# The split of the q and k weights on GpSimd, in three pieces over three attention units, and the norming of the second batch's x three units later

**Profile.** The page is one execution under the profiler, slowest core; times in us unless marked ns, Lnnn a source line. Parts: engine busy times, 40 slices in busy tenths (PEclk is TensorE's granted clock), DMA queues, the critical chain, the costliest instruction groups (busy, mean ns, idle before and its releaser), DMA issues. The chain is left out here.

```text
span 3371.3 us, 51692 instructions
## 1 busy us (share of the span) xinstructions
PE 3274.8 (97%) x18998; PEld 2070.7 (61%) x18998; DVE 2559.8 (76%) x3135; ACT 2143.8 (64%) x2835; POOL 805.5 (24%) x732
## 2 busy tenths in 40 slices
PE   6999999999999999999999999999999979999999
PEld 3555555555555555555555555554588867777787
DVE  6788888888888888888888888887533365664675
ACT  5677777777777777777777777776222224562564
POOL 1222222222222222222222222221111112341333
PEclk8999999999999999999999999999999989999999
DMA  2000000000000000000000000000100001112110
GB/s 84 6 2 1 2 2 1 2 1 2 2 1 2 1 2 2 1 2 1 2 2 1 2 1 2 1 1 13 63 26 25 13 0 45 32 26 63 26 40 37
DMA packets 33542, 45.13 MB, mean 13 GB/s; under 512 B 12320, under 2 KB 25120, under 8 KB 32160
## 3 DMA queue, kind: packets, MB, share of 16 engines
q1 hardware_dynamic: 33312, 42.00, 4.4%
HBM read 24.82 MB, written 4.59 MB: 9 GB/s over the span
## 5 line engine op out<-in xcount | busy, mean ns | idle before, releaser
L773 DVE SCALAR_TENSOR_TENSOR h1l<-p,h1h 128x1024 fp32r<-128x1024 f32 x1024 | 1205.9, 1219 | 268.5 <-ACT h1h L702 268.0
L702 ACT ACTIVATE h1h<-p 128x1024 fp32r<-128x1024 f32 x1024 | 995.0, 1024 | 495.3 <-PE p L608 495.1
L854 POOL TENSOR_TENSOR xr<-col_x,col_y 128x512 bf16<-128x512 bf16 x512 | 533.2, 1042 | 1775.5 <-PE p L608 1702.8
L620 PE MATMUL ring<-h1h,w2h 128*128 128x512 f32 x2048 | 862.0, 421 | 0.3 <-ACT h L708 0.3
L622 PE MATMUL ring<-h1h,w2l 128*128 128x512 f32 x2048 | 801.8, 391 | 0.0
L621 PE MATMUL ring<-h1l,w2h 128*128 128x512 f32 x2048 | 800.8, 391 | 0.0
L781 DVE TENSOR_SCALAR h<-ring,small 128x512 f32<-128x512 f32 x1024 | 718.5, 743 | 28.0 <-PE ring L622 28.0
L708 ACT ACTIVATE h<-ring,small 128x512 f32<-128x512 f32 x1024 | 704.1, 689 | 20.9 <-PE ring L622 18.0
L620 PEld LDWEIGHTS ring<-h1h,w2h 128*128 128x128 f32 x2048 | 384.1, 188 | 493.1 <-issue 428.3
L632 PE MATMUL sim<-h,small 128*32 128x512 f32 x4096 | 545.5, 605 | 0.0
L622 PEld LDWEIGHTS ring<-h1h,w2l 128*128 128x128 f32 x2048 | 384.9, 188 | 88.6
(11 more groups left out here) (206 smaller groups left out, 2908.5 us busy)
## 6 DMA issues: line engine op xcount, KB each, us to landing
raw<-in_w SPq DMA_DIRECT2D x16, 512.0 KB, 4.5
xs<-in_x SPq DMA_DIRECT2D x4, 1024.0 KB, 9.1
ao<-in_qkw SPq DMA_DIRECT2D x16, 256.0 KB, 4.5
qhl_r<-qlo SPq DMA_DIRECT2D x16, 256.0 KB, 4.0
khh<-khh SPq DMA_DIRECT2D x16, 256.0 KB, 4.9
kll<-kll SPq DMA_DIRECT2D x16, 256.0 KB, 5.1
out<-xs SPq DMA_DIRECT2D x16, 256.0 KB, 2.0
ow<-in_ow SPq DMA_DIRECT2D x1, 1024.0 KB, 14.4
```

What stands on the lines that cost most here:

```text
L620: nc.tensor.matmul(o, w2h[:, :], h1h[:, u, cols], start=True, stop=False)
L702: nc.scalar.activation(h1h[:, 2 * (s % 2) + jb, :], p1[:, jb, :], ACT.Relu).then_inc(hi_done, 1)
L773: nc.vector.scalar_tensor_tensor(out=h1l[:, u, :], in0=p1[:, jb, :], scalar=0.0, in1=h1h[:, u, :].bitcast(fp32), op0=ALU.max, op1=ALU.subt ...
L854: nc.gpsimd.tensor_tensor(xr[:, s % 2, :, :], col_x[:, r % 2, m, :][:, None, :].to_broadcast([P, HH // 2, WW]), col_y[:, r % 2, m, :][:, : ...
```

**Starting point.**

| what | value |
|---|---|
| time, median of 3 runs | 3372.76 us (3371.51 to 3372.94) |
| profiled execution, own time | 3373.06 us |
| its span | 3371.3 us |
| TensorE busy | 3274.8 us (97%) |
| VectorE busy | 2559.8 us (76%) |
| ScalarE busy | 2143.8 us (64%) |
| GpSimd busy | 805.5 us (24%) |
| TensorE busy, 2820 to 3055 us (units of the first batch) | 222.70 of 235 us |
| TensorE busy, 3090 to 3345 us (units of the second batch) | 244.69 of 255 us |

**Task.**

```python
xg = xf.reshape(b, N_GROUPS, c // N_GROUPS, T)
xn = (xg - mean) * jax.lax.rsqrt(var + EPS)
xn = xn.reshape(b, c, T) * gn_w[None, :, None] + gn_b[None, :, None]
qkv = jnp.einsum('oc,bct->bot', qkv_w, xn) + qkv_b[None, :, None]
q, k, v = jnp.split(qkv.reshape(b * N_HEADS, 3 * ch, T), 3, axis=1)
weight = jax.nn.softmax(jnp.einsum('bct,bcs->bts', q * scale, k * scale), axis=-1)
a = jnp.einsum('bts,bcs->bct', weight, v).reshape(b, c, T)
hout = jnp.einsum('oc,bct->bot', proj_w, a) + proj_b[None, :, None]
return (xn + hout).reshape(b, c, h, w)
```

**Change tried.** The split of one head pair's weights, in the loop over units, was one call after the multiplication of unit 3 (for the batch's third head pair) or of a unit with `v % 16 == 13`: a 128x1024 cast and a 128x1024 subtraction. It becomes three pieces after three consecutive units: the cast, the subtraction of the first two of four input chunks, the subtraction of the last two. `wqk_ready` now counts two steps for each head pair. The two splits ahead of the loop run their three pieces directly after one another. The multiply-add that norms the second batch's x, one 128x1024 chunk after each of four units, moves from units 4 to 7 to units 7 to 10.

```diff
@@ -1262,7 +1262,7 @@
                     else:
                         pe.wait_ge(rest_kept, n)
                     if t == 0:
-                        pe.wait_ge(wqk_ready, c + 1)
+                        pe.wait_ge(wqk_ready, 2 * (c + 1))
                     outs, tokens = slice((t // 2) * P, (t // 2 + 1) * P), slice((t % 2) * HALF, (t % 2 + 1) * HALF)
                     b, first = c // HP, c % HP == 0 and t == 0
                     for k in range(3):
@@ -1545,34 +1545,40 @@
 
             @block.gpsimd
             def _(pool):
-                def split_wqk(c):
-                    if c >= 2:
-                        pool.wait_ge(wqk_in, 32 * (c - 1))
-                        pool.wait_ge(made, 4 * (c - 1))
+                def split_wqk(c, piece):
                     raw = wqk[:, c % 2, 1, :, :]
-                    nc.gpsimd.tensor_copy(wqk_r[:, c % 2, 0, :, :], raw).then_inc(wqk_rounded, 1)
-                    pool.wait_ge(wqk_rounded, c + 1)
-                    nc.gpsimd.tensor_tensor(wqk_r[:, c % 2, 1, :, :], raw, wqk_r[:, c % 2, 0, :, :].bitcast(fp32), ALU.subtract).then_inc(wqk_ready, 1)
+                    if piece == 0:
+                        if c >= 2:
+                            pool.wait_ge(wqk_in, 32 * (c - 1))
+                            pool.wait_ge(made, 4 * (c - 1))
+                        nc.gpsimd.tensor_copy(wqk_r[:, c % 2, 0, :, :], raw).then_inc(wqk_rounded, 1)
+                    else:
+                        pool.wait_ge(wqk_rounded, c + 1)
+                        two = slice(2 * (piece - 1), 2 * piece)
+                        nc.gpsimd.tensor_tensor(wqk_r[:, c % 2, 1, two, :], raw[:, two, :],
+                                                wqk_r[:, c % 2, 0, two, :].bitcast(fp32), ALU.subtract).then_inc(wqk_ready, 1)
 
                 pool.wait_ge(aw_in, 96)
-                split_wqk(0)
+                for piece in range(3):
+                    split_wqk(0, piece)
                 nc.gpsimd.tensor_copy(vw_h, vpw).then_inc(vw_rounded, 1)
                 pool.wait_ge(vw_rounded, 1)
                 nc.gpsimd.tensor_tensor(vpw_r, vpw, vw_h.bitcast(fp32), ALU.subtract).then_inc(vw_rest_ready, 1)
-                split_wqk(1)
+                for piece in range(3):
+                    split_wqk(1, piece)
                 for u in range(B * UN2):
                     b, v = u // UN2, u % UN2
                     pool.wait_ge(inverse_ready, u + 1)
                     nc.gpsimd.tensor_scalar(pr[:, u % 4, :], pr[:, u % 4, :], rinv[:, u % 4:u % 4 + 1],
                                             1.0, ALU.mult, ALU.mult).then_inc(probs_ready, 1)
-                    if b == 0 and 4 <= v < 4 + CC:
-                        cc = v - 4
+                    if b == 0 and 7 <= v < 7 + CC:
+                        cc = v - 7
                         nc.gpsimd.tensor_scalar(xs[:, cc, 1, :], xs[:, cc, 1, :], gsc[:, cc, 1:2], gbi[:, cc, 1:2],
                                                 ALU.mult, ALU.add).then_inc(xn_second, 1)
-                    if v == 3:
-                        split_wqk(b * HP + 2)
-                    if v % 16 == 13 and v // 16 < HP - 1 and b * HP + v // 16 + 3 < B * HP:
-                        split_wqk(b * HP + v // 16 + 3)
+                    if 3 <= v <= 5:
+                        split_wqk(b * HP + 2, v - 3)
+                    if v % 16 >= 13 and v // 16 < HP - 1 and b * HP + v // 16 + 3 < B * HP:
+                        split_wqk(b * HP + v // 16 + 3, v % 16 - 13)
                     if 54 <= v < 60:
                         ci, half = (v - 54) // 2, v % 2
                         pool.wait_ge(att_rounded, 3 * b + ci + 1)
```

**Outcome.** Run time stayed within half a per cent, down by 0.27%.

The kernel with the change takes 3362.27 us, the median of nine runs (3360.58 to 3363.74); the kernel before, timed beside it, takes 3371.51 us (3369.78 to 3372.94). The ratio is 0.9973 with a 95% interval of 0.9965 to 0.9982.

A forecast was written before the change was run, and what follows sets the result against it. TensorE was taken to set the pace in the attention units, without slack to catch up after four stalls. Removing them, 4 x 1.62 = 6.5 us off 3372.8 us, gave 3366.3 us, range 3364.8 to 3368.6 us.

The forecast's parts named there:

- the four stalls: TensorE turns after units with v % 16 = 13 start late behind GpSimd's 2.38 us subtraction; 1.62 us lost each, 6.5 us together.
- The late starts: GpSimd multiplications behind the last half subtraction start 0.36 us late; 0.95 us of slack before the turn takes that.
- The split after unit 3 costs TensorE nothing: Splits after unit 3 cost TensorE nothing, since make steps widen those units.
- moving the norming gains nothing: Norming of x, 1.2 us, was free in units 4 to 7; moving it gains nothing by itself.
- the sum: Whole kernel: 4 x 1.62 = 6.5 us off 3372.8 us, giving 3366.3 us, just short of 0.2%.
- The range: Whole kernel: 3364.8 to 3368.6 us; faster by over 0.2% with 0.41, within 0.2% with 0.56, slower with 0.03.

**Why the prediction was wrong.**

The main cause of the measured 9.2 us is the removal of the four stalls behind the late splits, those after units with v % 16 = 13. In the kernel before, a turn on TensorE waited 1.55 to 1.56 us there for a multiplication on GpSimd, which stood behind a 2.38 us subtraction; afterwards no turn waits there. The four places became 1.65 + 3.31 + 1.62 = 6.6 us shorter. With only these splits in pieces the kernel took 3366.4 us when it was timed first and 3363.6 us on another chip, 5.9 and 7.9 us less than the kernel before beside it; with everything else of the change and these splits whole it took 3371.0 us, 1.3 us less, which its interval does not tell from none, and the stall of 1.62 us was back.

- "Four stalls, 1.62 us each, 6.5 us": right. 6.6 us were measured, and nothing caught up.
- "The late starts are covered by slack": right. The multiplication behind the last piece started late, and 0.64 us of the 0.95 us were left before its turn: 0.31 us late, where 0.36 us were forecast.
- "The split after unit 3 costs TensorE nothing, and moving the norming gains nothing": right as far as the traces reach. Units 0 to 14 of the first batch took 50.21 us before and 50.17 us after; in the second batch, units 3 to 5 took the same 8.6 us with the split after unit 3 whole and in pieces. Two kernels that differ in just these two parts, both with the late splits in pieces and the splits ahead of the loop whole, took 3363.6 and 3363.7 us, timed side by side.
- The step that failed is the sum, which held nothing but the four stalls, from a time of before that was 3372.8 us. First, the kernel before came out at 3371.5 us in nine runs, 1.2 us lower; 3371.5 - 6.6 is 3364.9 us. Second, the splits ahead of the loop were put at nothing. Their pieces brought 0.46 us in the stretch from the group norm to the first unit (55.35 us before, 54.89 us after); it was gone when these two splits alone were made whole (55.31 us), and there when the late splits alone were whole (54.88 us). The rows show how: between the halves of GpSimd's subtraction a small VectorE operation gets through. Third, TensorE's clock was put at no change. In the profiled executions it fell to the lower level three times in and ahead of units 0 to 5 of the second batch before, and once after: 2.0 us in these units (granted clock 0.84 and 0.91) and 0.16 us between the batches. 6.6 + 0.5 + 0.2 + 2.0 = 9.3 us is what the two profiled executions differ by from the group norm on. That the medians differ by nearly the same, 9.2 us, is partly luck: the profiled execution of before, 3373.1 us, took 1.6 us more than the median of its kernel. How much of the 9.2 us the clock brings from median to median is not shown.
- The range, 3364.8 to 3368.6 us, named no source but the stalls and the late starts, and nothing by which more than the four stalls could be gained. Clock losses of this size were in the trace of before, as eight matmuls of 3.32 us in place of 2.11 us behind a wait of 2.06 us.

The 2.0 us were gained in no instruction that the change touches; that its new timing brings them is likely and not shown. In the second batch the change does nothing ahead of the split after unit 3, and in the kernel before the long turn and make step begin at 3127.44 us, ahead of that split (3129.86 us). With the late splits alone in pieces, and that split whole, the 2.0 us were gained as well. In the profiled executions, units 0 to 5 lost at this place, against the 17.6 us at full clock: 3.2 us in both of the kernel before, 1.2 us in both of the kernel after and in both with the late splits alone in pieces, 1.6 us with all but the splits ahead of the loop in pieces, and nothing with all but the late splits in pieces. With all but the late splits in pieces the ten times lie in two groups some 4 us apart, and each execution of the faster group has a mean granted clock of 0.991, each of the slower one 0.990; so the clock goes with such differences within one kernel. What stays open is whether the whole change makes the shorter loss more likely: its 16 times all lie between 3360.6 and 3363.7 us, while those of its parts spread over 4 to 6 us, and those of the kernel before over up to 6 us, and no part could be named that does it.

**What to carry to other kernels.**

Work that a mostly idle engine does between two steps of a chain has to fit the gap that the engine has there plus the slack of the consumer, however low its busy share is; here GpSimd was busy 24% of the span and still held TensorE for 1.6 us each time. Cutting the work into pieces no longer than gap and slack together (here 1.28 us against 0.92 + 0.95 us), one behind each step, gave the whole stall back, and its worth could be summed from the distance of two consumers with and without the stall: 6.5 us summed, 6.6 us measured. Where the trace of before shows an engine's clock falling after short waits, add the cost of one step at the low clock (1.6 us here) to both sides of the range: in these runs it came and went in units that the change does not touch.

**What the runs showed of the hardware that was not expected.**

TensorE's granted clock fell after waits as short as those of the first units of a batch (1.82 us on the exponential, 2.06 us on a copy), but not each time. In an execution of the kernel before, the make step behind the 2.06 us wait took 3.32 us, and in one of the kernel after 2.11 us, with the same instructions ahead of it in these units, and a step at the lower level cost about 1.6 us in all. At the opening of this part, where TensorE is nearly idle, the granted clock is 0.50 of full speed, 1.2 of 2.4 GHz, here:

```profile
2768.00:2770.00 2.00, 0.27 (x2) 0.28 (x2) 1.67 (x1) 0.00 (x0) 1.92 (x2) 0.50 0.00 0
```

This is the kernel before. The Trainium skill says in "TensorE: Matmul & The Clock Gate", section "What's actually happening", that the gate has just these two levels; the trace agrees: the eleven two-microsecond stretches from 2764 to 2786 us show 0.50, those before 2762 and after 2788 us 1.00, with one value between at each change (0.66 and 0.86).

A VectorE operation on eight columns was held for up to 4.34 us by a GpSimd subtraction of 128x2048, which the change does not cut. Cutting the 128x1024 subtraction ahead of it in two was enough to let one such operation through between the halves: the first took 0.66 us after, where it had taken 1.52 us before.
